# Summing each block of 128 edges into a fixed run of 16 target nodes

## The diff under test

Every block of 128 edges gets a fixed run of 16 target nodes (SPAN) among the 32 of its gathered tile: the run begins at node 0, 0, 2, 6, 10, 14, 16, 16, 16 for the nine blocks (STARTS). The codes are 8 x 16 = 128, counted from the run's first node, so that the tables of zeros and ones are half as wide. One comparison per gathered tile makes the ten tables, where five made two each. Each of the 18 matmuls now streams 128 columns, and writes them as eight runs of 16 numbers (one for each type) that lie 32 apart in PSUM, at the place of the block's run; the first and the ninth block go first. The edges counted as inside are those within their block's run. The index fill of the blocks' first nodes becomes three fills. The semaphore counts follow; the buffer `hot_code` is half as long.

```
+SPAN = 16
+CODES = R * SPAN
+STARTS = tuple(min(max(4 * k - 6, 0), FEW - SPAN) for k in range(CAP))
+STRETCHES = ((0, 2, 0), (2, 6, 4), (6, CAP, 0))
...
-        e.iota(rows_i[:, 0:RUN], pattern=[[P, RUN // each], [FEW, PARTS_OF], [0, CAP]], base=0, channel_multiplier=0).then_inc(s_rsel, 1)
+        for lo, hi, grow in STRETCHES:
+            e.iota(rows_i[:, 0:RUN].rearrange("p (w k) -> p w k", k=CAP)[:, :, lo:hi],
+                   pattern=[[FEW, RUN // CAP], [grow, hi - lo]], base=STARTS[lo], channel_multiplier=0).then_inc(s_rsel, 1)
...
-            step(e.tensor_scalar(inside, near_node, 0.0, float(FEW - 1), ALU.max, ALU.min))
+            step(e.tensor_scalar(inside, near_node, 0.0, float(SPAN - 1), ALU.max, ALU.min))
...
-            step(e.scalar_tensor_tensor(code, real, float(FEW), near_node, ALU.mult, ALU.add))
+            step(e.scalar_tensor_tensor(code, real, float(SPAN), near_node, ALU.mult, ALU.add))
...
-                shape = [P, 1, CODES, 2]
-                for k in range(CAP // 2):
-                    at = w * CAP + 2 * k
-                    e.tensor_tensor(g.hot_code[:, w % 2, k:k + 1, :, :], g.iota2[:, 1:CODES + 1, :].unsqueeze(1),
-                                    g.code[:, at:at + 2].unsqueeze(1).unsqueeze(1).to_broadcast(shape),
-                                    ALU.is_equal).then_inc(s_code, 1)
+                shape = [P, CAP // 2, CODES, 2]
+                e.tensor_tensor(g.hot_code[:, w % 2, :, :, :], g.iota2[:, 1:CODES + 1, :].unsqueeze(1).to_broadcast(shape),
+                                g.code[:, w * CAP:(w + 1) * CAP].rearrange("p (k i) -> p k i", i=2).unsqueeze(2).to_broadcast(shape),
+                                ALU.is_equal).then_inc(s_code, 1)
...
-                for k in range(BLOCKS):
+                sums = g.ps_out[:, w % 2, 1024:1024 + R * FEW].rearrange("p (r n) -> p r n", r=R)
+                halves = (0, BLOCKS - 1) + tuple(range(1, BLOCKS - 1))
+                for x, k in enumerate(halves):
                     for part in range(2):
-                        last = e.matmul(g.ps_out[:, w % 2, 1024:1024 + CODES], g.picked[:, w % 2 * BLOCKS + k, part, :],
-                                        g.hot_code[:, w % 2, k // 2, :, k % 2], start=k + part == 0,
-                                        stop=k + part == BLOCKS)
+                        last = e.matmul(sums[:, :, STARTS[k]:STARTS[k] + SPAN], g.picked[:, w % 2 * BLOCKS + k, part, :],
+                                        g.hot_code[:, w % 2, k // 2, :, k % 2].rearrange("p (r n) -> p r n", r=R),
+                                        start=x + part == 0, stop=x + part == BLOCKS)
```

More of the change, by code:

```diff
@@ L64 @@
 RUN = SPARSE // RUNS * PARTS_OF * CAP
-CODES = R * FEW
+SPAN = 16
+CODES = R * SPAN
+STARTS = tuple(min(max(4 * k - 6, 0), FEW - SPAN) for k in range(CAP))
+STRETCHES = ((0, 2, 0), (2, 6, 4), (6, CAP, 0))
 PAIRS = 4
@@ L219, in gpsimd @@
         each = PARTS_OF * CAP
-        e.iota(rows_i[:, 0:RUN], pattern=[[P, RUN // each], [FEW, PARTS_OF], [0, CAP]], base=0, channel_multiplier=0).then_inc(s_rsel, 1)
+        for lo, hi, grow in STRETCHES:
+            e.iota(rows_i[:, 0:RUN].rearrange("p (w k) -> p w k", k=CAP)[:, :, lo:hi],
+                   pattern=[[FEW, RUN // CAP], [grow, hi - lo]], base=STARTS[lo], channel_multiplier=0).then_inc(s_rsel, 1)
         e.iota(rows_i[:, RUN:2 * RUN], pattern=[[0, RUN // CAP], [P, CAP]], base=0, channel_multiplier=0).then_inc(s_rsel, 1)
-        e.wait_ge(s_rsel, 5)
+        e.wait_ge(s_rsel, 4 + len(STRETCHES))
         for j in range(RUN // each):
@@ L546, in begins @@
                      stop=True)
-            e.wait_ge(s_rsel, 5 + 2 * RUNS)
+            e.wait_ge(s_rsel, 4 + len(STRETCHES) + 2 * RUNS)
             e.wait_ge(s_rcode, 1)
@@ L1676, in few @@
                     e.wait_ge(s_p, job[NT - 1] + 1)
-                e.tensor_scalar(rows_few[:, :, at:at + FEW], g.ps_out[:, w % 2, 1024:1024 + CODES].rearrange(
+                e.tensor_scalar(rows_few[:, :, at:at + FEW], g.ps_out[:, w % 2, 1024:1024 + R * FEW].rearrange(
                     "p (r n) -> p r n", r=R), scales[y][1], COUNT, ALU.mult, ALU.mult).then_inc(s_few, 1)
@@ L1883, in few @@
                 wt = y * GATHERED + w
-                e.wait_ge(s_code, (wt + 1) * (CAP // 2))
+                e.wait_ge(s_code, wt + 1)
                 e.wait_ge(s_got[w % 2], 16 * BLOCKS * (wt // 2 + 1))
```

## The program it belongs to

```
h_rel = einsum('ni,rio->rno', h, W)           # 8 types
msg   = h_rel[etype, src]
agg   = segment_sum(msg, dst, num_segments=N)
out   = agg + h @ loop_w + b
```

## Baseline

| | us |
|---|---|
| device time, median of 3 runs | 2899.14 |
| the three runs | 2898.20, 2899.14, 2923.24 |
| span of the profiled execution, first to last instruction | 2555.2 |
| PE busy | 1957.3 (77%), 11712 matmuls |
| DVE busy | 1320.5 (52%), 3185 instructions |
| ACT busy | 672.7 (26%) |
| POOL busy | 1480.3 (58%) |

### Profiler output for the unedited kernel

How to read it: one execution, slowest core, us unless ns; L and a number is a source line. 1 busy time by engine, 2 the same in 40 slices (tenths; PEclk the granted TensorE clock), 3 DMA queues, 4 the chain that set the end, 5 groups by cost and what they waited for, 6 DMA issues and landing times.

```text
span 2555.2 us, 33445 instructions
## 1 busy us (share of the span) xinstructions
PE 1957.3 (77%) x11712; PEld 1075.9 (42%) x11712; DVE 1320.5 (52%) x3185; ACT 672.7 (26%) x1332; POOL 1480.3 (58%) x1529
## 2 busy tenths in 40 slices
PE   8855544554455544438999999999999999999996
PEld 4411111111111111125556555555555565577775
DVE  6576666666766666654322222222323333367775
ACT  4354454554445444424300000000000000100000
POOL 5477777777777777771166666664676667500000
PEclk8765565656565656568999999999999999999998
DMA  6655555555555555565454444445444444400000
GB/s 205 194 161 167 159 167 161 167 161 164 160 168 164 165 164 166 162 213 184 140 187 160 163 157 155 154 153 171 147 153 152 142 162 159 126 32 1 1 6 22
DMA packets 183330, 370.17 MB, mean 145 GB/s; under 512 B 38760, under 2 KB 119254, under 8 KB 174838
## 3 DMA queue, kind: packets, MB, share of 16 engines
q1 hardware_dynamic: 129208, 263.74, 29.1%
q0 software_dynamic: 48704, 101.21, 15.3%
q10 hardware_dynamic: 5246, 3.03, 0.4%
HBM read 232.54 MB, written 135.28 MB: 144 GB/s over the span
## 4 chain that ended last, share of the span: by engine, by line
PE 49%; DVE 3%; ACT 1%; issue 1%; DMA 0%; SPq 0%; ACTq 0%
PE ps_out L1910 26%; PE ps_out L1272 11%; PE ps_out L1890 6%; PE ps_out L1866 4%; PE ps_t L1343 1%; DMA bias<-in_L_gnn_ln_b 0%; DVE arena L1655 0%; PE ps_t L1840 0%; PE ps_out L1331 0%; PE ps_out L1880 0%; ACT H L875 0%; ACT H L882 0%; DVE H L1510 0%; DVE CS L1500 0%; DVE H L1511 0%
## 5 line engine op out<-in xcount | busy, mean ns | idle before, releaser
L946 POOL DMA_INDIRECT arena<-table_rel,key_rel x784 | 778.1, 992 | 245.5 <-issue 234.8
L1620 POOL DMA_INDIRECT arena<-table_cut,src_at x324 | 312.0, 963 | 256.2 <-DMA table_cut<-Z 103.2
L1063 PE MATMUL ps_t<-arena 128*128 128x50 f16 x1568 | 96.6, 213 | 462.1 <-DVE arena L975 462.1
L965 DVE SCALAR_TENSOR_TENSOR arena<-arena,keep_max 128x128 f32<-128x128 f32 x784 | 274.6, 350 | 322.6 <-DMA arena<-table_rel,key_rel 309.7
L1620 POOL DMA_INDIRECT arena<-table_next,src_at x324 | 315.5, 974 | 179.0 <-issue 91.8
L1128 ACT ACTIVATE arena<-ps_out 128x800 fp8e4<-128x800 f32 x512 | 399.9, 835 | 44.3 <-PE ps_out L1076 44.2
L1076 PE MATMUL ps_out<-arena 128*128 128x400 f16 x1024 | 375.0, 503 | 43.2 <-ACT arena L1128 43.2
L1910 PE MATMUL ps_out<-arena,Z 128*128 128x512 fp8e4 x1600 | 350.6, 379 | 0.9 <-DVE Z L868 0.9
L1910 PE MATMUL ps_out<-arena,cut 128*128 128x512 fp8e4 x1600 | 350.2, 379 | 0.0
L1063 PEld LDWEIGHTS ps_t<-arena 128*128 128x128 f16 x1568 | 79.2, 116 | 542.7 <-DVE arena L975 523.6
L981 DVE TENSOR_TENSOR arena<-iota,arena 128x1072 f16<-128x1072 f16 (+1 forms) x384 | 271.4, 707 | 0.0
(11 more groups left out here) (313 smaller groups left out, 2026.3 us busy)
## 6 DMA issues: line engine op xcount, KB each, us to landing
arena<-adjacency SPq DMA_DIRECT2D x64, 1600.0 KB, 6.9
adjacency<-arena SPq DMA_DIRECT2D x160, 320.0 KB
running_rows<-arena SPq DMA_DIRECT2D x392, 128.0 KB
arena<-adjacency_plain SPq DMA_DIRECT2D x50, 400.0 KB, 7.5
arena<-table_rel,key_rel POOLq DMA_INDIRECT x784, 2.9
table_rel<-arena SPq DMA_DIRECT2D x13, 512.0 KB, 3.9
adjacency_plain<-adj SPq DMA_DIRECT2D x50, 128.0 KB, 2.4
table_rel<-adj SPq DMA_DIRECT2D x12, 512.0 KB, 3.9
```

Of the source, the lines that this page charges most:

```text
L946: e.indirect_dma_start(message(g, t), None, table, bass.IndirectOffsetOnAxis(key[:, t:t + 1], 0)).then_inc(s_msg[t % both], 16)
L965: e.scalar_tensor_tensor(fold(t), fold(t - 1), g.keep_max[:, t:t + 1], message(g, t), ALU.add, ALU.max).then_inc(s_run, 1)
L1063: e.matmul(out[:, :, w * WIN:(w + 1) * WIN], g.hot_low[:, q % 2, w // 2, :, w % 2], g.hot_flat[:, q % 2, w // 2, :, w % 2].rearrange("p (a ...
L1620: e.indirect_dma_start(g.picked[:, w % 2 * BLOCKS + k, :, :].rearrange("p a f -> p (a f)"), None, tables[y], bass.IndirectOffsetOnAxis(g.s ...
```

## Timing with the edit

Change in run time: -1.4%.

The changed kernel takes **2862.52 us** (median of four runs, 2835.16 to 2865.68), the kernel before beside it 2903.93 (four runs): a ratio of 0.9855, 95% interval [0.9821, 0.9889], or 41 us less. The forecast was 2845, 54 us less; the range held the time, the direction was right, and a fourth to a third of the expected gain did not come.

The account below looks back on a forecast made before the run. TensorE was taken to bound the two relational passes. Matmul saving 69.1 us, less 7.7 (gather waits), 2.9 (ScalarE's copy) and 4 (low clock), gave 54.5 us off 2899.1: 2845 us, range 2831 to 2875.

Parts of the forecast that it names:

- The matmuls: Gathered tiles on TensorE: 1296 matmuls at 60 ns instead of 113.3, saving 69.1 us over 72 tiles.
- (a): Gathered matmuls: weight loads become the bound, no matmul under 97 ns, gain 18 us, 2881 us; chance 0.10.
- (c): Gathered matmuls: writing in short runs costs, 220 ns a matmul, 139 us lost, 3038 us; chance 0.03.
- (d): Edges outside their block's 16 nodes raise the flag; the general path runs, some 6,800 us more; chance 0.01.
- The comparison: VectorE, per gathered tile: one of 1280 elements takes 0.82 us; 0.9 us saved lies beside TensorE's work, counted at nothing.
- (e): VectorE's comparison was what released TensorE's waits after all; 6.7 us more go, 2835 us; chance 0.07.
- The waits for gathers: TensorE before gathered tiles, gathers behind adjacency loads: each of eight waits grows by 0.96 us, costing 7.7 us.
- (b): Saved time becomes waiting for gathers: four more tiles caught behind loads, plus low clock; gain 30 us, 2869; chance 0.17.
- the give-back: Relational passes: losses set against the saving, 7.7 us gather waits, 2.9 us waits for ScalarE's copy, 4 us low clock.
- I leave that remainder as it is: Whole kernel: the median's 343.9 us above the profiled span of 2555.2 us was carried unchanged into the forecast time.
- GpSimd's waiting: GpSimd's waits for the gathered matmuls, 134.1 us in all, were to fall by 50 to 70 us.
- The clock: Sign in the later profile: more than two falls of the granted clock inside the passes.

Follow-up runs that it names:

- e1: The kernel before the change, not edited, run again for a second profile: 2884.18 us at a span of 2882.3.
- e2: The changed kernel, not edited, run again for a tighter ratio and a second profile: 0.9829 of the kernel before, 2839.59 us.
- e3: The kernel before with one comparison per gathered tile in place of five, matmuls still 256 columns wide: 1.0051 of the kernel before.
- e4: The changed kernel with its comparison cut again into five, matmuls still 128 columns wide: 0.9886 of the kernel before.
- e9: The changed kernel, not edited, timed beside its version with a third buffer for gathered rows on one chip: 0.9871 of the kernel before.
- e6: The changed kernel gathering only the first two gathered tiles of each pass (36 gathers instead of 648): 0.9389 of the kernel before, 2712.98 us.
- e7: The kernel before gathering only the first two gathered tiles of each pass (36 gathers of 648): 0.9607 of the kernel before, 2779.27 us.
- e8: The changed kernel whose gathered matmuls stream 64 columns instead of 128, half of each run left out: 0.9847 of the kernel before.

## Looking back

### Why the prediction was right, and where it was wrong

**The matmuls: right.** 60 ns were taken from a line between two rows of other shapes; 58 were measured, 71.5 us gross against 69.1. Tiles that no pause touched got all of it: the median time from one gathered tile's start to the next went from 14.95 us (e1) to 13.95 (e2). The rule of the Trainium skill, "TensorE: Matmul & The Clock Gate", section "Back-to-back issue gap", about 81 ns at 128 columns, is not what this trace shows: 58 ns in a stream in which each matmul has its own weights, and 29 at 64 columns. Rivals (a) and (c) fall by the same rows, (d) by the measured time.

**The comparison: right** at 0.82 us in length (0.81). That it counts for nothing on the path agrees with e3, by which rival (e) falls; e4 beside e2 leaves room for up to 1% beside narrow matmuls.

**The waits for gathers: right in place, the size not shown.** The prediction let them grow from 17.7 to some 25 us. In the three profiles of the changed kernel the heads of tiles wait 14.6 to 17.9 us, at seven to nine tiles, the same as before or next to them (13, 20, 27 and 32 in a pass). That is 11 to 15 us more than in e1, but no more than in the two other profiles with matmuls of 256 columns, 18.4 (the first) and 20.2 (e3). So no growth is shown, and 3.3 in e1 may be the exception. One of these waits, for the earlier trace rows, in the timeline of e2:

```profile
1687.86 0.32 SPq L1641 DMA_DIRECT2D arena<-adjacency  x1
...
1687.91 0.95 POOL L1625 DMA_INDIRECT arena<-table_cut,src_at  x1 [0.30 <-issue]
...
1690.61 0.39 PE L1869 MATMUL ps_out<-w,tT 128*128 128x128 f32 x2
...
1694.63 2.08 PE L1895 MATMUL ps_out<-arena 128*128 128x128 f16 x18 [3.63 <-issue]
```
The load is issued at 1687.86, the tile's last gather at 1687.91, and TensorE waits 3.63 us. Behind it the granted clock is 0.50 (1695 to 1697 us), and 18 matmuls take 2.08 us instead of 1.20. The caught tiles of rival (b), four more of them, did not come.

**The term that was mis-sized is the give-back**, what the saved time loses again to waits and low clock: 7.7 + 2.9 + 4 = 14.6 us in the sum, but 30 by the medians of the result and of e2 (71.5 less 41 and 42), and 36 beside e9. The pair e6 and e7 shows that it hangs on the gathers: with them gone, the change keeps 66 of its 71.5 us. How it divides is not settled, since single profiles of one kernel differ by as much. The waits at the heads of tiles are no safe part of it, as said. The prediction let TensorE's waits for ScalarE's copies grow by 2.9 us; they are 14.9 to 23.1 us in the three profiles of the changed kernel (L1883 and L1843), and 6.0 and 5.4 in e1 and e3. In e2 the longest, 7.1 us, is one in which ScalarE's copy itself comes that late, so it may belong to a pause. Time at the low clock is 130 to 137 us, and 113 and 120 in e1 and e3. The pauses as counted in the table are not longer in sum: 110 to 119 us, and 130 and 116 in e1 and e3. The slowest tiles show no gain: nine in ten tiles come within 21.98 us in e1, within 22.22 in e2.

**Why it was missed:** the step "I leave that remainder as it is". 343.9 us between span and median were treated as time outside the work. They were time inside it, 191 us in the first layer's gathers (1206.7 against 1016.0) and 104 us in the very passes that the change shortens (1082.2 against 977.8), where e1 has twelve pauses and the first profile none. A sum from the first profile could price the matmuls, and did so within 4%; it could not tell in how much of the passes TensorE sets the pace. That a matmul made shorter within a pause saves nothing is argued from the spacing there, and e8 shows that it isn't the whole: all of 37.6 us was lost, in pauses or not.

**GpSimd's waiting** was to fall by 50 to 70 us; it fell by 36 (223.4 in e1 to 187.7) and 44 (to 179.3 in e2); against the 134.1 of the first profile, from which the forecast was made, it did not fall. **The clock** fell more than twice in the passes, as said; but it does so 14 times in the kernel before as well, so that this sign told nothing.

Rival (b) at 2869 was nearer to the measured 2862.5 than the forecast (6.5 us against 17.5), and its idea, saved time turning into waiting and low clock, is near to what took the missing part; but its mechanism (four more tiles caught behind loads) was not what happened. So the range held the time in part by luck: its upper end was set by rivals (b) and (a), for reasons that did not come true.

No version here that does all the work beats the changed kernel. One that spaces the gathers out without leaving any away was not tried.

### What to carry to other kernels

Compare the span of a profile with the timed runs before building on it: where they differ by a tenth, as here, the rows still gave the prices of instructions, but not the waits, and a second profile showed in which stages the difference lay. A saving on the busiest engine was kept here where that engine sets the pace, 66 of 71.5 us without gathers beside it and 35 to 42 with them; so ask how much of a stage is disturbed, and discount the saving. Two profiles of one kernel can differ in a wait by more than the effect that is looked for: compare several before a wait is said to have grown. Running further ahead was not free: a third buffer removed the waits at the heads of tiles and cost 13 us.

### What the runs showed of the hardware

- Matmuls with their own weights each, back to back at the full clock: 113 ns at 256 columns, 58 at 128, 29 at 64; the last two with the output written in eight runs of 16 or 8 numbers.
- With nine gathers of 1.25 us to a tile there are ten to twelve pauses in the passes of the kernel before and of the changed kernel, mostly 50 to 68 gathers apart, each 3 to 16 us long. In them TensorE's instructions mostly come 0.70 us apart or at multiples of that, and the granted clock often falls to 0.50 in or behind them (13 to 17 falls). With 64 rows to a gather there are as many; with five gathers of nine to a tile, one at the start of each pass and two of 2.2 and 3.5 us; with no gathers, one at the start of each pass. The cause is open.
- The same program can run without these pauses in its passes: 2555.2 us of span in the first profile, 2882.3 in the second. Why it did so once is open too.
